# Two matmuls of a windowed attention stage contract over 64 rows instead of 128

## The chip, the cores and the metric

One core of a Trainium2 chip runs the whole program. The metric is the device time of one execution in microseconds (us), given as the median of several runs. Next to it stands the span of one profiled execution, from its first to its last instruction. Engines are named as the profile does: PE (TensorE matmuls), PEld (TensorE weight loads, which overlap PE), DVE (VectorE), ACT (ScalarE), POOL (GpSimd), SP (SyncE, which issues the transfers).

## The reference

Eight sequences of 512 tokens with 128 features go through a layer norm. The result feeds two branches, whose product is added to the input:

```
xn = _layernorm(x, axis=-1)
s = _L0_attn_ref(xn, Wq, Wk, Wv, Wo)      # 16 heads of 8, each query sees its last 64 keys
g = _silu(_L0_ffn_ref(xn, ...))           # 16 experts (4 chosen) and a shared one
x = x + s * g
```

The attention part, which the change touches, is for each head `softmax(q k^T / sqrt(8))` over a window of 64 keys that ends at the query's own position, times `v`, and then the output projection.

## The kernel before, in words

The first half of the program (up to about 286 us) does the norm, the projections of q, k and v, the routing and the expert layers. The second half is the attention over blocks: 8 sequences ("batches", index b) of 8 blocks of 64 queries (index k), 64 steps in all, with the 16 heads in two halves (h) of 8. A block of 64 queries sees 128 keys. One PSUM bank holds the scores of one half block as 128 keys x (8 heads x 64 queries); four banks (`SBANKS`) go round, so that each half block finds its bank again two steps later.

PE runs an order written out by hand in `step` (lines 1160 and on). In the step of block k it issues:

- `scores` for block k (line 1087): for each half h it waits until the bank is free (`prob_ok`, the exponentials of the half block that had it two steps ago), then writes the window mask as one matmul (L1098: weights `mask_t` or `mask_first`, moving `ident_q`, 512 columns, contracted over 128 rows), and adds 8 score matmuls (L1100: contracted over `ROWS` = 48 rows, 64 columns each).
- `values` for block k-3: 16 matmuls of 50 columns (L1132, L1133), contracted over 128 keys.
- `shift` for block k-1 (line 1109): it waits for `nm_ok` (the negated maxima) and adds them to the scores that stand in PSUM: 2 halves x 16 matmuls of 32 columns (L1114: weights `head_row`, moving `nm`, contracted over 128 rows). After each half `shift_ok` is counted, for which ACT's exponential waits.
- in even steps `project_out` (L1143, two instructions), in odd steps `tokens_back` (L1147, one); then `rows_transpose` (L1138) and `max_transpose` (L1107), which turns the row maxima of block k.

DVE does per step: two `row_max` (L866, on the scores of block k), a reciprocal and a sum (L890, L894) and `normalise` (L901) for block k-3, and for block k `minus_max` (L873, waits for `max_transpose`), `max_high` (L879) and `max_low` (L883, which frees the shift of the next step), with `gated` (L909) or `residual` (L914) between. ACT does per step two exponentials (L629, the reader of the shifted scores), two small copies (L646) and two casts (L636). POOL does two subtractions (L504), which `values` waits for two steps later. SP issues transfers that none of the changed lines touches.

What lies in the rows that the change leaves out: `mask_t` and `mask_first` are set to zero as a whole and then filled in rows 0 to 63 only; `ident_q` is zero with ones where row and query agree, in rows 0 to 63; `head_row` is zero with ones in rows 0 to 31 and 32 to 63; `nm` is zero as a whole, and rows 0 to 63 are written in each step. So rows 64 to 127 add zeros to every sum. `BLK` is 64 and `HALF_ROWS` is 32.

Of the kernel before, what the change touches and what calls it, by code (L numbers as in the profile page):

```python
# [34 lines left out]
BLK = WINDOW  # L35
BLOCKS = SEQ // BLK
HALVES = 2
HB = BLOCKS * HALVES
POS = HEADS // HALVES
HALF_ROWS = 2 * HEADS  # L40
# [14 lines left out]
SBANKS = 4  # L55
# [7 lines left out]
def build(nc, x, wq, wk, wv, wo, gate_k, gate_b, w_gate, w_up, w_down, sw_gate, sw_up, sw_down, out):  # L63
# [8 lines left out]
    with ctx:  # L72
        def sb(name, shape, dt):
            return ctx.enter_context(nc.sbuf_tensor(name, shape, dt))
# [4 lines left out]
        def wait(eng, s, v):  # L79

            if isinstance(v, int) and v <= 0:
                return
            eng.wait_ge(s, v)
# [24 lines left out]
        ident_q = sb("ident_q", [P, POS, BLK], bf16)  # L108
        head_row = sb("head_row", [P, HALF_ROWS, P], bf16)
# [50 lines left out]
        nm = [sb(f"nm{p}", [P, BLK // 2], bf16) for p in range(2)]  # L160
# [16 lines left out]
        ps_s, ps_pv, ps_o, ps_mx = bank[0:SBANKS], bank[4:6], bank[6], bank[7]  # L177
# [774 lines left out]
        def _(pe):  # L952
            mm = nc.tensor.matmul
# [9 lines left out]
            for n in range(4):  # L963
                last = nc.tensor.transpose(ps_y[:, n * D:(n + 1) * D], w_raw[:, n, :], ident[:, :])
# [120 lines left out]
            def heads(h):  # L1085

                return [h * PAIRS + pr + other * (HEADS // 2) for pr in range(PAIRS) for other in range(2)]

            def scores(b, k):
                u, at = k // UNIT_BLOCKS, k % UNIT_BLOCKS * BLK  # L1090
                if k % UNIT_BLOCKS == 0:
                    pe.wait_ge(stack_in[u], 16 * STACK_LOADS * (b + 1))
                for h in range(HALVES):
                    n = (b * BLOCKS + k) * HALVES + h
                    wait(pe, prob_ok, n - SBANKS + 1)
                    dst = ps_s[(k * HALVES + h) % SBANKS]
                    mask = mask_first if k == 0 else mask_t
                    mm(dst[:, :], mask[:, :], ident_q[:, :, :].rearrange("r h q -> r (h q)"), start=True, stop=True)  # L1098
                    for pos, head in enumerate(heads(h)):
                        last = mm(dst[:, pos * BLK:(pos + 1) * BLK], k_stack[u][0:ROWS, head, at:at + 2 * BLK],  # L1100
                                  q_stack[u][0:ROWS, head, at:at + BLK], start=False, stop=True, skip_group_check=True)
                    last.then_inc(score_ok, 1)
# [6 lines left out]
            def shift(j, k):  # L1109
                pe.wait_ge(nm_ok, j + 1)  # L1110
                for h in range(HALVES):
                    for row in range(2 * POS):
                        cols = slice(row * BLK // 2, (row + 1) * BLK // 2)
                        last = mm(ps_s[(k * HALVES + h) % SBANKS][:, cols], head_row[:, h * 2 * POS + row, :], nm[k % 2][:, :],  # L1114
                                  start=False, stop=True, skip_group_check=True)
                    last.then_inc(shift_ok, 1)

# [32 lines left out]
            for k in range(DOWN_LAG):  # L1150
                if k == DOWN_LAG - 1:
                    pe.wait_ge(hid_ok, ALL_CHUNKS)
                    pe.wait_ge(const_ok, 4)
                    scores(0, 0)
                down(ALL_CHUNKS - DOWN_LAG + k)

            def step(b, k, first=False, tail=False):
                j = b * BLOCKS + k

                def has(lag):  # L1160
                    return not (first and k < lag) and not (tail and k >= lag)
                if not tail and not (first and k == 0):
                    scores(b, k)
                if has(PV_LAG):
                    values(b if k >= PV_LAG else b - 1, (k - PV_LAG) % BLOCKS, j - PV_LAG)
                if has(1):
                    shift(j - 1, k - 1)
                if first and k == OUT_LAG:
                    pe.wait_ge(g_ok, BATCH)
                if has(OUT_LAG):  # L1170
                    out_b, t = b if k >= OUT_LAG else b - 1, (k - OUT_LAG) % BLOCKS // 2
                    if k % 2 == 0:
                        project_out(out_b, t)
                    else:
                        tokens_back(out_b, t)
                if has(O_LAG):
                    rows_transpose(j - O_LAG, (k - O_LAG) % 2)
                if not tail:
                    max_transpose(j, k)
# [28 lines left out]
```

## Time and profile before

| what | before |
|---|---|
| median of 3 runs | 491.42 us (487.61 to 493.28) |
| the profiled execution: its time | 493.64 us |
| the profiled execution: its span | 491.8 us |
| mean granted TensorE clock over the span | 0.947 |
| instructions | 15597, of them 5468 matmuls and as many weight loads |

The profiled execution's time is 1.8 us above its span: that much lies around the instructions. Busy times are sums of the recorded durations; matmuls are pipelined and the ends of their records are modelled, so a PE that is shown busy may still be waiting for its pipeline. The starts of records are the better guide on PE.

### The profile page before, as it was taken

The page shows a single profiled execution, that of the slowest core. Times are in us where ns is not written, and L with a number is a line of the kernel's source. Part 1 is how long each engine was busy: PE and PEld are TensorE (multiplying, and loading weights), DVE is VectorE, ACT ScalarE, POOL GpSimd, SP SyncE. Part 2 cuts the span into 40 slices and gives each one's busy share as a digit, 9 for nine tenths or more (in the row PEclk, how much of TensorE's full clock was granted, in tenths as well). Part 3 has the DMA queues.
Part 4 walks back from the last instruction along what each step waited for, and adds up shares of the span by engine and source line. Part 5 has one row for each costly group of instructions (what it writes and reads, how often), then busy time and mean ns, then how long its engine had stood idle before and what let it go on. Part 6 is the DMA issues. An engine that isn't in the chain of part 4 may idle for free.

```text
span 491.8 us, 15597 instructions
## 1 busy us (share of the span) xinstructions
PE 435.0 (88%) x5468; PEld 327.5 (67%) x5468; DVE 369.2 (75%) x945; ACT 293.6 (60%) x621; POOL 315.2 (64%) x285
## 2 busy tenths in 40 slices
PE   2826697978799999999999879899999999999994
PEld 1715476756577777777777547677777777777773
DVE  5896775477954656556555749879999999999994
ACT  4232222543455565656565637768888888878783
POOL 6852833543698765656657436757777777777773
PEclk9999978997899999999999959979999999999996
DMA  7944000003333243347633844718383738473500
GB/s 182 216 106 129 1 0 3 0 16 99 85 94 107 67 133 97 103 106 161 185 99 102 168 66 91 141 42 165 67 158 73 157 75 157 75 156 76 116 11 23
DMA packets 59745, 48.09 MB, mean 98 GB/s; under 512 B 16320, under 2 KB 56128, under 8 KB 58176
## 3 DMA queue, kind: packets, MB, share of 16 engines
q1 hardware_dynamic: 59712, 47.68, 43.6%
q8 instruction: 17, 0.28, 0.3%
q14 instruction: 16, 0.13, 0.1%
HBM read 24.85 MB, written 22.81 MB: 97 GB/s over the span
## 4 chain that ended last, share of the span: by engine, by line
PE 64%; DVE 5%; SPq 4%; POOL 4%; issue 2%; DMA 2%; ACT 1%; POOLq 0%; ACTq 0%; DVEq 0%
PE bank L1114 10%; PE bank L1100 9%; PE bank L957 8%; PE bank L1098 8%; PE bank L958 8%; PE bank L959 8%; PE bank L1132 4%; PE bank L1133 3%; PE bank L1143 2%; DMA q_stack<-q_scr 2%; PE bank L1048 2%; POOL h_lo L471 2%; SPq L291 2%; PE bank L1138 1%; PE bank L1107 1%
## 5 line engine op out<-in xcount | busy, mean ns | idle before, releaser
L471 POOL TENSOR_TENSOR h_lo<-hid,h_hi 128x512 fp32r<-128x512 f32 x72 | 93.1, 1296 | 87.9 <-ACT h_hi L601 87.4
L846 DVE TENSOR_TENSOR sil<-sil,bank 128x512 f32<-128x512 f32 x64 | 44.0, 687 | 68.0 <-PE bank L959 52.1
L504 POOL TENSOR_TENSOR work<-hid,work 128x512 f16<-128x512 f32 x64 | 72.8, 1158 | 34.1 <-ACT work L636 33.6
L504 POOL TENSOR_TENSOR work<-sil,work 128x512 f16<-128x512 f32 x64 | 72.8, 1158 | 33.1 <-ACT work L636 33.1
L866 DVE TRANSPOSE_TENSOR_REDUCE mx<-bank 128x16 f32<-128x512 f32 x128 | 84.7, 697 | 12.0 <-PE bank L1100 8.8
L596 ACT ACTIVATE sil<-bank 128x512 f32<-128x512 f32 x72 | 43.1, 598 | 58.3 <-PE bank L959 57.6
L1114 PE MATMUL bank<-nm,head_row 128*128 128x32 bf16 x2048 | 61.2, 177 | 0.1
L1114 PEld LDWEIGHTS bank<-nm,head_row 128*128 128x128 bf16 x2048 | 56.1, 96 | 0.3 <-DVE nm L883 0.2
L601 ACT CAST h_hi<-hid 128x512 fp32r<-128x512 f32 x72 | 44.1, 612 | 11.5 <-DVE hid L849 5.8
L629 ACT ACTIVATE hid<-bank 128x512 f32<-128x512 f32 x64 | 34.7, 595 | 25.3 <-PE bank L1114 21.3
L1098 PE MATMUL bank<-ident_q,mask_t 128*128 128x512 bf16 x112 | 45.6, 407 | 4.8 <-DMA q_stack<-q_scr 4.7
L849 DVE TENSOR_TENSOR hid<-sil,bank 128x512 f32<-128x512 f32 x64 | 44.0, 687 | 5.0 <-PE bank L1048 2.8
L629 ACT ACTIVATE sil<-bank 128x512 f32<-128x512 f32 x64 | 34.7, 595 | 19.6 <-PE bank L1114 17.6
L1132 PE MATMUL bank<-v_win,work 128*128 128x50 bf16 x512 | 36.7, 188 | 3.3 <-POOL work L504 2.5
L957 PE MATMUL bank<-h_hi,dn_hi 128*128 128x512 f32 x72 | 37.4, 519 | 1.4 <-POOL h_lo L471 1.4
L636 ACT CAST work<-hid 128x512 f16<-128x512 f32 x64 | 36.4, 616 | 0.8
L636 ACT CAST work<-sil 128x512 f16<-128x512 f32 x64 | 36.4, 616 | 0.7
L1133 PE MATMUL bank<-v_win,work 128*128 128x50 bf16 x512 | 35.9, 185 | 0.2 <-issue 0.2
L1132 PEld LDWEIGHTS bank<-v_win,work 128*128 128x128 f16 x512 | 29.4, 97 | 7.3 <-ACT work L646 3.2
L1100 PEld LDWEIGHTS bank<-q_stack,shared 48*128 48x128 bf16 x512 | 19.6, 98 | 18.3 <-issue 18.3
L894 DVE TENSOR_REDUCE o_sum<-bank 128x128 f32<-128x384 f32 x64 | 31.6, 494 | 0.0
L1133 PEld LDWEIGHTS bank<-v_win,work 128*128 128x128 f16 x512 | 30.2, 97 | 0.3 <-issue 0.3
(200 smaller groups left out, 1099.8 us busy)
## 6 DMA issues: line engine op xcount, KB each, us to landing
v_win<-v_scr SPq DMA_DIRECT2D x16, 400.0 KB, 3.2
q_scr<-qk_part SPq DMA_DIRECT2D x96, 64.0 KB, 2.0
q_stack<-q_scr SPq DMA_DIRECT2D x16, 384.0 KB, 7.3
k_scr<-qk_part SPq DMA_DIRECT2D x48, 80.0 KB, 2.1
k_stack<-k_scr SPq DMA_DIRECT2D x8, 480.0 KB, 5.8
shared<-k_scr SPq DMA_DIRECT2D x8, 480.0 KB, 5.8
v_scr<-v_tok SPq DMA_DIRECT2D x16, 200.0 KB, 2.2
k_scr<-qk_part SPq DMA_DIRECT2D x48, 64.0 KB, 2.0
```

The lines of the kernel that those rows point to most:

```text
L471: nc.gpsimd.tensor_tensor(h_lo[h][:, :], hid[h][:, :], h_hi[h][:, :].bitcast(f32), ALU.subtract).then_inc(hlo_ok, 1)
L504: nc.gpsimd.tensor_tensor(p_lo[k], prob[k][:, :], p_hi[k], ALU.subtract).then_inc(plo_ok, 1)
L601: nc.scalar.copy(h_hi[c % HBUFS][:, :], hid[c % HBUFS][:, :]).then_inc(hhi_ok, 1)
L629: nc.scalar.activation(prob[at][:, :], ps_s[at][:, :], ACT.Exp).then_inc(prob_ok, 1)
L636: nc.scalar.copy(p_hi[at], prob[at][:, :]).then_inc(phi_ok, 1)
L866: nc.vector.tensor_reduce(mx[k % 2][:, h * 2 * POS:(h + 1) * 2 * POS], ps_s[(k * HALVES + h) % SBANKS][:, :].rearrange("p (n q) -> p n q", ...
L957: mm(dst, a_hi, b_hi, start=start, stop=False)
L1098: mm(dst[:, :], mask[:, :], ident_q[:, :, :].rearrange("r h q -> r (h q)"), start=True, stop=True)
L1100: last = mm(dst[:, pos * BLK:(pos + 1) * BLK], k_stack[u][0:ROWS, head, at:at + 2 * BLK], q_stack[u][0:ROWS, head, at:at + BLK], start=Fal ...
L1114: last = mm(ps_s[(k * HALVES + h) % SBANKS][:, cols], head_row[:, h * 2 * POS + row, :], nm[k % 2][:, :], start=False, stop=True, skip_gro ...
L1132: mm(dst, p_hi[at][:, cols], v, start=True, stop=False)
L1133: last = mm(dst, p_lo[at][:, cols], v, start=False, stop=True)
```

## The change

Both matmuls read only partitions 0 to 63 of their two operands. Nothing else is edited: as many instructions, the same columns, the same order, waits and counts.

```diff
@@ scores
-                    mm(dst[:, :], mask[:, :], ident_q[:, :, :].rearrange("r h q -> r (h q)"), start=True, stop=True)
+                    mm(dst[:, :], mask[0:BLK, :], ident_q[0:BLK, :, :].rearrange("r h q -> r (h q)"), start=True, stop=True)
@@ shift
-                        last = mm(ps_s[(k * HALVES + h) % SBANKS][:, cols], head_row[:, h * 2 * POS + row, :], nm[k % 2][:, :],
+                        last = mm(ps_s[(k * HALVES + h) % SBANKS][:, cols], head_row[0:2 * HALF_ROWS, h * 2 * POS + row, :], nm[k % 2][0:2 * HALF_ROWS, :],
                                   start=False, stop=True, skip_group_check=True)
```

## Rows read from the trace of the kernel before

**Rows 1.** The page, part 1: busy time, share of the span, instructions.

```profile
PE 435.0 (88%) x5468; PEld 327.5 (67%) x5468; DVE 369.2 (75%) x945; ACT 293.6 (60%) x621; POOL 315.2 (64%) x285
```

**Rows 2.** Windows, core 0: stretch, then busy PE, PEld, DVE, ACT, POOL; PEclk; DMA.

```profile
440.00:460.00 20.00, 19.72 (x450) 14.87 (x445) 19.27 (x59) 16.02 (x38) 14.99 (x14) 1.00 0.56 110
```

**Rows 3.** The chain that ended last, in order of time: start, us, engine, line.

```profile
334.75 0.79 PE bank L1114 x32
...
473.85 0.79 PE bank L1114 x32
```

**Rows 4.** Timeline of PE, two steps: start, us, engine, line, operation, tiles, shapes, count.

```profile
388.49 0.39 PE L1098 MATMUL bank<-ident_q,mask_t 128*128 128x512 bf16 x1
388.81 0.40 PE L1100 MATMUL bank<-q_stack,k_stack 48*128 48x64 bf16 x8
...
389.80 0.20 PE L1132 MATMUL bank<-v_win,work 128*128 128x50 bf16 x1
...
390.22 0.95 PE L1114 MATMUL bank<-nm,head_row 128*128 128x32 bf16 x32
391.02 0.31 PE L1147 MATMUL bank<-ident,work 128*128 128x128 f32 x1
...
391.28 0.28 PE L1107 MATMUL bank<-ident,mx 128*32 128x128 f32 x1
391.54 0.39 PE L1098 MATMUL bank<-ident_q,mask_t 128*128 128x512 bf16 x1
...
394.08 0.47 PE L1143 MATMUL bank<-work,wo_t 128*128 128x128 f32 x2
...
394.49 0.27 PE L1107 MATMUL bank<-ident,mx 128*32 128x128 f32 x1
394.60 0.39 PE L1098 MATMUL bank<-ident_q,mask_t 128*128 128x512 bf16 x1
```

**Rows 5.** Timeline of weight loads (PEld), same steps; in brackets idle before, and releaser.

```profile
388.80 0.29 PEld L1100 LDWEIGHTS bank<-q_stack,k_stack 48*128 48x128 bf16 x8 [0.23 <-issue]
...
391.54 0.10 PEld L1098 LDWEIGHTS bank<-ident_q,mask_t 128*128 128x128 bf16 x1 [0.17 <-ACT sil L629]
```

**Rows 6.** Timeline of ACT, same steps: the exponentials.

```profile
390.89 1.09 ACT L629 ACTIVATE sil<-bank 128x512 f32<-128x512 f32 x2 [0.51 <-PE bank L1114]
```

**Rows 7.** Timeline of PE in the expert layers, around a matmul over 80 rows.

```profile
201.44 0.40 PE L958 MATMUL bank<-xt_lo,up_hi 128*128 128x512 f32 x1
201.68 0.40 PE L959 MATMUL bank<-xt_hi,up_lo 128*128 128x512 f32 x1
201.92 0.39 PE L1048 MATMUL bank<-c_part,expert_row 80*128 80x512 bf16 x1
...
202.38 0.40 PE L958 MATMUL bank<-xt_lo,wt_hi 128*128 128x512 f32 x1
```

**Rows 8.** Timeline of DVE, the same two steps of attention.

```profile
386.85 1.31 DVE L866 TRANSPOSE_TENSOR_REDUCE mx<-bank 128x16 f32<-128x512 f32 x2
...
388.69 0.28 DVE L873 TENSOR_REDUCE nm_f<-bank 32x32 f32<-32x128 f32 x1
...
389.91 1.31 DVE L866 TRANSPOSE_TENSOR_REDUCE mx<-bank 128x16 f32<-128x512 f32 x2
...
391.70 0.26 DVE L873 TENSOR_REDUCE nm_f<-bank 32x32 f32<-32x128 f32 x1
391.89 0.55 DVE L901 TENSOR_TENSOR o_norm<-o_sum,o_rec 128x128 f32<-128x128 f32 x1
...
392.96 1.31 DVE L866 TRANSPOSE_TENSOR_REDUCE mx<-bank 128x16 f32<-128x512 f32 x2
```

**Rows 9.** Timeline of DVE at the first step of a later batch.

```profile
407.54 0.27 DVE L901 TENSOR_TENSOR o_norm<-o_sum,o_rec 128x128 f32<-128x128 f32 x1
```

**Rows 10.** Timeline of POOL, around Rows 8 and Rows 9.

```profile
390.02 2.27 POOL L504 TENSOR_TENSOR work<-hid,work 128x512 f16<-128x512 f32 x2 [0.78 <-ACT work L636]
...
405.30 2.27 POOL L504 TENSOR_TENSOR work<-sil,work 128x512 f16<-128x512 f32 x2 [0.78 <-ACT work L636]
```

## The prediction

> **What bounds the kernel now.** I read the page first: PE is the busiest engine, 88% of the span against 75% for DVE [rows 1]. Shares over the whole span mix stages, so the next view was the busy time by stretch. Both changed lines run only in the attention part, and there PE is busy 19.72 of 20 us and DVE 19.27, at full clock [rows 2]: two engines without visible idle time, and the question is which one makes the other wait. The chain of work that ended last answers it in part: between the first and the last row shown it consists of the `shift` matmuls, 46 pieces from 334.75 to 473.85, one per step, and a mask at each turn of the batch loop [rows 3]; the distance is 139.1 us over 45 steps, 3.09 us each with the turns of the loop over batches.
>
> The timelines of one odd and one even step then give the parts. On PE a step runs from mask to mask: 388.49 to 391.54 is 3.05 us (odd, with `tokens_back`), 391.54 to 394.60 is 3.06 us (even, with `project_out`) [rows 4]. In the odd step the weight load of the next mask stands idle for 0.17 us until ACT's exponential has freed the bank [rows 5]; the mask then comes 0.26 us after `max_transpose`, where in the even step it comes after 0.11 [rows 4]. So PE has 0.15 us of slack in odd steps and none in even ones.
>
> The wait closes a cycle: mask to first shift, 388.49 to 390.22, is 1.73 us; first shift to the exponential, 390.22 to 390.89, is 0.67; exponential to the mask that waits for it, 390.89 to 391.54, is 0.65 [rows 4, 6]. The sum is the odd step's 3.05 us. DVE runs its own list beside it: 386.85 to 389.91 is 3.06 us, 389.91 to 392.96 is 3.05 [rows 8]. It waits only in the even step: there `minus_max` starts 1.84 us after `row_max`, in the odd step 1.79 [rows 8]. So without PE, DVE's two steps would take 6.06 us, against the 6.11 that they take (388.49 to 394.60 [rows 4]).
>
> **What the change does to a mask or a shift matmul by itself: nothing.** The count and the columns stay. The shift's 32 matmuls go out in 0.80 us (390.22 to 391.02 [rows 4]), 25 ns each, and the score matmuls, over 48 rows and with twice the columns, hold 28 ns each (eight loads in 0.29 us, of which the last lasts about 0.10, so seven distances in 0.19 [rows 5]). Fewer rows do not lengthen the pace, and nothing here says that they shorten it.
>
> **What it does to the boundaries.** Between mask and scores PE stops. Two matmuls of 512 columns in sequence stand 0.24 us apart (201.44 to 201.68 [rows 7]), but the first score matmul comes 0.32 us after the mask [rows 4], and its weights are not loaded ahead: 0.23 us idle before the load, put down to no other engine [rows 5]. From the first mask to the first `values` matmul it takes 1.31 us (388.49 to 389.80 [rows 4]); two masks at 0.24 and 16 scores at 0.028 make 0.93; the other 0.38 us are four boundaries: mask to scores, scores to mask, mask to scores, scores to values. That is 0.10 us for each crossing between 128 and 48 rows. The matmul over 80 rows in the expert layers pays none of it: three distances from 201.68 to 202.38 take 0.70 us, 0.23 each [rows 7]. So what costs seems to be crossing between a full array and one of at most 64 rows, not any difference in rows.
>
> The Trainium skill, TensorEngine Tiling (Array Packing), section Key Properties, says that a change of the tiling mode drains the engine, and that a change of tile alone doesn't. The four crossings of 0.10 us in this trace agree with that rule [rows 4].
>
> After the change mask (64 rows) and scores (48) are alike, and three crossings go: 0.30 us. Shift is now unlike its neighbours, and three crossings come: values to shift, shift to `project_out` or `tokens_back`, and `max_transpose` to mask. No row shows these three; the nearest are the four of above, and I take 0.10 each. Bounds: 0.07 if short matmuls drain faster (nothing excludes a gain), 0.16 if the drain after the fp32 transposes is dearer, or exposes more of their weight loads than it does now. Scores to values stays. So PE's own sum per step does not change; what changes is where its stops lie:
>
> - Even step: 3.06 - 0.30 + 0.30 = 3.06 us, as now.
> - Odd step: 3.05 less the slack of 0.15 is 2.90 us of work, and 2.90 - 0.30 + 0.30 = 2.90. It can be used if the cycle through the exponential allows it: 1.73 - 0.30 + 0.10 (the crossing to shift) + 0.67 + 0.65 = 2.85 us. It does, by 0.05.
> - By PE, two steps then take 5.96 instead of 6.11 us: 0.075 us per step.
>
> **What is late next: DVE.** Its two steps want 6.06 us, which is 0.025 us per step less than now. Part of that is not its own: `normalise` takes 0.55 us while POOL's two subtractions run (390.02 to 392.29), and 0.27 us in a step where they are just about over (405.30 to 407.57) [rows 8, 9, 10]. When DVE is what PE waits for, shift follows `max_low` without delay, exponentials, casts and POOL's work move earlier against DVE's list, and `normalise` meets less of POOL. So the gain lies between 0.025 (DVE as it is) and 0.075 us per step (PE's limit). Nothing tells me which end is nearer, and I take the middle, 0.05.
>
> The other effects are small. `max_transpose` comes 0.10 us earlier after its mask (-0.30 + 0.10 + 0.10), so the engine that waits for it, DVE, loses nothing. Behind the crossing to shift wait ACT's exponentials; it is in the cycle above. No transfer, queue or wait is moved. At the seven turns of the batch loop the extra time is the loop's and stays.
>
> **The sum.** The steps of batches 1 to 7 are 56; those of batch 0 run partly without `values`, at changing clock and beside loads, and I count nothing for them. 56 x 0.05 = 2.8 us. The profiled execution's span goes from 491.8 to 489.0 us, its time from 493.6 to 490.8. The profiled execution lies 2.2 us above the median of the runs shown, 491.42, so the median goes to 488.6 us, 0.6% less. The case's own bounds: 56 x 0.025 = 1.4 to 56 x 0.075 = 4.2 us, so 487.2 to 490.0.
>
> **The rivals.**
>
> *Same total, no gain (0.20).* PE makes as many crossings as before, four per step, and DVE is already the bound, with its wait of 0.05 us only moved. For it: both engines are full [rows 2], and the even step has no slack. Against it: the odd step's 0.15 us of idle time before the mask [rows 4, 5]. Time 491.4 us. By the rule cited above, counted without regard to place, the same comes out: as many changes of mode, as many drains, no gain.
>
> *Dearer crossings (0.13).* The three new ones sit beside fp32 transposes and beside matmuls of 25 ns, whose loads are now hidden. Each ns that a new crossing costs above 100 adds six to two steps; at 0.125 us the gain of 0.15 is gone, at 0.16 two steps take 5.96 + 6 x 0.06 = 6.32, 0.105 us per step more than now, 5.9 us in 56 steps: 497.3 us. From 0.154 us on it is over 1% slower.
>
> *Any difference in rows counts (0.09).* If 64 against 48 rows is a crossing too, none of the four goes and three come. Even step 3.36 us, odd step 2.90 + 0.30 = 3.20: 6.56 against 6.11 in two steps, 0.22 us per step, 12.6 us: 504.0. The undisturbed matmul over 80 rows [rows 7] speaks against it.
>
> *More than the forecast (0.10).* The new crossings cost 0.07 and `normalise` gets clear of POOL, up to 0.28 us per step for DVE [rows 8, 9]. PE's two steps fall to 5.96 - 6 x 0.03 = 5.78, and PE rather than DVE sets them: 0.165 us per step at best, 9.2 us; half of it, 4.6 us, is likelier, which gives 486.8, and the end of it 482.2.
>
> **How the numbers follow.** The forecast has 0.48. A measurement of this kernel tells a change of about 1% (4.9 us) from none. Faster than that: most of the last rival and a little of the forecast with the runs' own spread, 0.15. Slower: the rows rival, 0.09, and the part of the dearer crossings past 0.154 us, with the spread 0.10: together 0.19. The rest, 0.66, is within 1%. The runs shown spread 3.8 us below and 1.9 above their median; the low end is 488.6 less 4.6, 484.0, the high end the dearer crossings at 0.16, 497.0, which leaves out the rows rival and the ends of the others.
>
> **What would show it.** In the profile after: the weight loads of the first score matmuls no longer idle 0.23 us, mask to `values` near 0.93 + 0.10 = 1.03 us instead of 1.31; the first shift matmul some 0.13 us after the last of `values` instead of 0.025, and the first transpose or projection likewise after the last shift; the odd step shorter than the even one, or both near 3.0 us with PE waiting for `nm` before shift (then DVE is the bound). I am wrong if mask to `values` keeps its 1.31 us, if a new crossing shows well above 0.10, or if the step stays at 3.06 while DVE shows idle time.

## The result, and the profile after

The changed kernel takes 572.3 us (median of 10 runs) where the kernel before takes 490.6 beside it: 1.167 times as long, interval 1.163 to 1.171. One of the ten took 630.6 us at a mean granted clock of 0.584, where the others stand at 0.70 to 0.71, and the ratio leaves it out. The forecast was 488.6 us, with a range of 484.0 to 497.0. The number and the order of the instructions are the same on every engine, so the time has to come from what each of them takes or waits for.

The page after, part 1 and the line of part 2 with the granted TensorE clock in tenths (to set beside [rows 1]):

```profile
PE 518.4 (91%) x5468; PEld 388.7 (68%) x5468; DVE 375.0 (66%) x945; ACT 297.3 (52%) x621; POOL 314.7 (55%) x285
...
PEclk9758779898999999999755555555555555555555
```

PE's busy time grows by 83 us with as many matmuls; that of DVE, ACT and POOL hardly moves. The clock line says why: from the 21st slice on it stands at 5, which is 1.2 GHz instead of 2.4, and stays there for the rest of the span. More closely, the clock falls at 277 us. The windows of the attention part (columns as in [rows 2]):

```profile
270.00:277.00 7.00, 6.23 (x122) 4.32 (x119) 5.34 (x13) 5.27 (x9) 2.04 (x3) 0.99 0.76 190
280.00:300.00 20.00, 16.64 (x265) 12.12 (x262) 11.72 (x35) 9.60 (x22) 8.71 (x8) 0.50 0.37 67
...
440.00:460.00 20.00, 20.00 (x326) 15.24 (x324) 13.56 (x39) 10.82 (x26) 10.41 (x10) 0.50 0.37 73
```

The last row answers to [rows 2]: PE shows itself busy for all of the 20 us, gets through 326 matmuls instead of 450, and DVE is busy for 13.56 us instead of 19.27. The chain that ended last, two shifts that stand eight steps apart:

```profile
340.45 0.96 PE bank L1114 x32
...
376.88 0.96 PE bank L1114 x32
```

That is 36.43 us per batch, where eight steps at the 3.09 us of [rows 3] make 24.7. Six batches at 11.7 us more are 70 us; batch 1 adds 8. That makes the 78 us by which the two profiled executions differ (spans of 570.3 and 491.8 us). Where the steps spend it is seen on PE's timeline of one odd step (columns as in [rows 4]):

```profile
433.56 0.60 PE L1098 MATMUL bank<-ident_q,mask_t 64*128 64x512 bf16 x1
433.96 0.63 PE L1100 MATMUL bank<-q_stack,shared 48*128 48x64 bf16 x8
...
436.16 1.03 PE L1114 MATMUL bank<-nm,head_row 64*128 64x32 bf16 x32
437.13 0.47 PE L1147 MATMUL bank<-ident,work 128*128 128x128 f32 x1
...
437.61 0.42 PE L1107 MATMUL bank<-ident,mx 128*32 128x128 f32 x1
437.96 0.60 PE L1098 MATMUL bank<-ident_q,mask_t 64*128 64x512 bf16 x1
```

The step takes 4.40 us. The longest matmul, the mask, takes 0.40 us to the first score, which in a kernel at 2.4 GHz takes 0.23 (below). DVE, which was nearly full, now waits for PE in every step; the waits of that stretch say so (engine, line, released by: us in total, times, longest):

```profile
DVE nm_f L873 <- PE bank L1107: 56.1, 46, 1.4
```

So PE alone bounds the attention part now, at half its clock.

### The profile page after: what moved, and what is told of

It is laid out like the page before. It is cut to its first block, busy times and chain, and to the rows that moved or that the text cites. A ratio compares the mean times of both kernels' runs of the same rounds, so it can differ in the third digit from the quotient of the medians.

```text
span 570.3 us, 15597 instructions
## 1 busy us (share of the span) xinstructions
PE 518.4 (91%) x5468; PEld 388.7 (68%) x5468; DVE 375.0 (66%) x945; ACT 297.3 (52%) x621; POOL 314.7 (55%) x285
## 4 chain that ended last, share of the span: by engine, by line
PE 75%; DVE 11%; SPq 5%; POOL 3%; DMA 3%; issue 2%; ACT 1%; POOLq 0%; ACTq 0%; DVEq 0%
PE bank L1114 10%; PE bank L1098 10%; PE bank L1100 9%; PE bank L957 8%; PE bank L958 8%; PE bank L959 8%; PE bank L1132 5%; PE bank L1143 4%; PE bank L1133 4%; PE bank L1138 2%; PE bank L1107 2%; PE bank L1147 2%; PE bank L1048 2%; DMA q_stack<-q_scr 2%; POOL h_lo L471 1%
## 5 line engine op out<-in xcount | busy, mean ns | idle before, releaser
L1098 PE MATMUL bank<-ident_q,mask_t 64*128 64x512 bf16 x112 | 67.1, 599 | 3.4 <-DMA q_stack<-q_scr 3.4
L873 DVE TENSOR_REDUCE nm_f<-bank 32x32 f32<-32x128 f32 x64 | 17.8, 279 | 73.9 <-PE bank L1107 73.9
L1114 PE MATMUL bank<-nm,head_row 64*128 64x32 bf16 x2048 | 65.9, 184 | 0.0
L1114 PEld LDWEIGHTS bank<-nm,head_row 64*128 64x128 bf16 x2048 | 59.3, 101 | 4.3
L1132 PE MATMUL bank<-v_win,work 128*128 128x50 bf16 x512 | 51.7, 218 | 2.2 <-POOL work L504 1.3
L1133 PE MATMUL bank<-v_win,work 128*128 128x50 bf16 x512 | 51.4, 218 | 0.0
L1132 PEld LDWEIGHTS bank<-v_win,work 128*128 128x128 f16 x512 | 43.1, 117 | 9.1 <-ACT work L646 2.8
L1100 PEld LDWEIGHTS bank<-q_stack,shared 48*128 48x128 bf16 x512 | 36.9, 129 | 17.9 <-issue 17.9
L1100 PEld LDWEIGHTS bank<-q_stack,k_stack 48*128 48x128 bf16 x512 | 35.5, 126 | 16.8 <-issue 16.1
L1133 PEld LDWEIGHTS bank<-v_win,work 128*128 128x128 f16 x512 | 44.7, 120 | 0.0
L1100 PE MATMUL bank<-q_stack,shared 48*128 48x64 bf16 x512 | 40.4, 240 | 0.0
L1100 PE MATMUL bank<-q_stack,k_stack 48*128 48x64 bf16 x512 | 38.9, 236 | 0.0
```

The costliest lines, as they stand in the source:

```text
L1098: mm(dst[:, :], mask[0:BLK, :], ident_q[0:BLK, :, :].rearrange("r h q -> r (h q)"), start=True, stop=True)
L1132: mm(dst, p_hi[at][:, cols], v, start=True, stop=False)
L1133: last = mm(dst, p_lo[at][:, cols], v, start=False, stop=True)
```

## The experiments

In the diffs, `m` and `s` stand for the rows of mask and shift; the changed kernel has 64 and 64. Time of the kernel before beside the runs: 489.5 to 492.4 us.

**Each half of the change alone, and fewer rows without a moved crossing.** Two things differ between the kernels: the rows that the matmuls fill, and where PE crosses between full arrays and those of at most 64 rows. The first four runs part them.

```diff
-   mm(dst[:, :], mask[:, :], ident_q[:, :, :]...)
+   mm(dst[:, :], mask[0:m, :], ident_q[0:m, :, :]...)
-   head_row[:, ..., :], nm[k % 2][:, :]
+   head_row[0:s, ..., :], nm[k % 2][0:s, :]
    # e1: m=64, s=128   e2: m=128, s=64   e3: m=80, s=80   e4: m=96, s=96
```

Mask alone: 

> Only the mask contracts over 64 rows; shift keeps 128. Three theories of why the clock stayed at 1.2 GHz in the attention part of the changed kernel. ROWS: it is the number of rows that the matmuls fill. Then half of the change may keep the clock or lose it; if it loses it, the steps go from 3.09 us to about 4.3 and the time to about 555 to 570 us. CROSSINGS: it is where PE stops to cross between a full array and one of at most 64 rows (after shift and before the next mask). Here two crossings are left per step (max_transpose to mask, scores to values) instead of four, so the clock should stay at 2.4 GHz and the time be 486 to 491 us. CHANCE: the clock only fell before the attention began, as it also did before, and did not happen to come back: then this kernel's clock returns as in the kernel before, 486 to 491 us.

Shift alone: 

> Only shift contracts over 64 rows; the mask keeps 128. Six crossings per step instead of four. CROSSINGS: the clock is lost, steps of about 4.7 us, 575 to 590 us. ROWS: as many columns lose rows as in the run with the mask alone (2 x 512 against 32 x 32 per step), so the clock does the same in both. If the clock stays at 2.4 GHz, two more crossings of 0.10 us make steps of about 3.2 us and 495 to 499 us.

Both over 80 rows: 

> Mask and shift both contract over 80 rows, which the expert layers' 80-row matmul shows to cross nothing towards full ones: the crossings are those of the kernel before, only rows go. CROSSINGS: 2.4 GHz as before, 489 to 493 us. ROWS: fewer rows than 128, so the clock should again stay at 1.2 GHz in the attention: steps of about 4.5 us and some 570 us.

Both over 96 rows: 

> Mask and shift both contract over 96 rows, crossings as before. CROSSINGS: 489 to 493 us at 2.4 GHz. ROWS: between the kernel before and the run with 80 rows: if rows decide, the clock returns later than in the kernel before or not at all, 495 to 570 us.

Measured: mask alone 483.6 us, shift alone 583.1 (the clock lost and six crossings paid), both over 80 rows 573.0 (two executions each), both over 96 rows 487.1 (one execution). One window of each in steady state, of the run over 80 rows and then of the one over 96:

```profile
440.00:460.00 20.00, 20.00 (x307) 13.99 (x304) 13.37 (x40) 11.73 (x29) 9.38 (x9) 0.50 0.34 71
```

```profile
440.00:460.00 20.00, 19.72 (x443) 14.79 (x439) 19.26 (x59) 16.39 (x40) 14.96 (x14) 1.00 0.43 96
```

Over 80 rows every crossing is where the kernel before has it, and the clock is lost all the same. The crossings theory falls; it is the rows. They hold zeros in both operands (rows 64 to 127 of `nm`, `head_row`, `ident_q` and the masks): in this kernel leaving out zeros costs the clock. The mask alone, with two crossings fewer, gets its clock back, at 306 us, and shift alone does not: that the two count alike, as ROWS had it for the shift run, falls too. That the mask alone is faster than the kernel before is told by its repeated run, below; here the interval of the ratio, 0.964 to 1.010, still holds 1.

**Which of the two matmuls it is.**

> Shift over 80 rows, mask over 128; no crossing is moved. If shift's rows are what the clock hangs on: 1.2 GHz through the attention, 565 to 575 us. If mask and shift count alike: the clock comes back, later than before, 488 to 500 us.

> Mask over 80 rows, shift over 128; no crossing is moved, so the steps stay at 3.06 us at full clock: 488 to 496 us if the clock comes back as with the mask over 64 rows; 565 to 575 us if that came from its fewer crossings and not from shift's rows.

Measured, one execution each: 519.0 us with shift over 80 rows, which neither of its two forecasts had, and 496.0 with the mask over 80, the upper end of its first. Two windows of the run with shift over 80 rows:

```profile
340.00:380.00 40.00, 40.00 (x620) 28.66 (x618) 27.03 (x79) 22.26 (x53) 19.84 (x18) 0.50 0.44 87
400.00:440.00 40.00, 39.43 (x897) 29.93 (x894) 38.47 (x118) 32.47 (x78) 29.17 (x27) 1.00 0.60 118
```

The clock fell at 280 us, stayed down for 109 us, came back at 389 and then stayed up to 505 us, with the same program in every step. With the mask over 80 rows the clock fell twice and came back twice, at 299 and 333 us (in the kernel before at 296 and 327). So shift's rows weigh more than the mask's, though both stream 1024 columns per step; shift has 32 weight loads for them and the mask two, but whether that is the reason was not tried. And the two windows above, of one and the same loop, at 1.2 and at 2.4 GHz, say that it is not the steady loop alone that decides.

**Does a clock that is up come down over 64 rows, or does one that is down not come up?**

```diff
-   scores(b, k)
+   scores(b, k, P if first else 64)            # e5: batch 0 full;  e15: if first or k < 4;  e17: if first or k < 1
-   shift(j - 1, k - 1)
+   shift(j - 1, k - 1, P if first else 64)
```

> Batch 0 runs with mask and shift over 128 rows, batches 1 to 7 (the loop) over 64 rows each, as in the changed kernel. RAMP: the rows only matter while the clock has to come back from 1.2 GHz; it comes back in batch 0 and stays at 2.4 GHz in the loop. Then the steps show what the forecast was about: 2.96 to 3.03 us, 23.9 to 24.5 us per batch, 484 to 490 us. STEADY: the rows of the loop hold the clock down by themselves: it comes back in batch 0, falls again in batch 1 and stays down; 36.4 us per batch and 555 to 568 us.

The two executions took 568.0 (the profiled one) and 520.9 us; the second lies between the two forecasts. The windows of the first steps over 64 rows in the profiled one, and the matmul that ends a stop of PE:

```profile
301.50:307.40 5.90, 5.90 (x140) 4.81 (x139) 5.76 (x19) 5.00 (x13) 4.60 (x5) 1.00 0.59 114
307.40:313.40 6.00, 4.91 (x106) 3.79 (x105) 5.68 (x18) 4.41 (x11) 4.43 (x5) 1.00 0.81 158
313.40:320.00 6.60, 6.60 (x111) 4.93 (x108) 3.90 (x11) 3.64 (x9) 3.08 (x3) 0.50 0.77 123
```

```profile
313.06 0.20 PE L1133 MATMUL bank<-v_win,work 128*128 128x50 bf16 x1 [1.09 <-issue]
```

The steps over 64 rows start at 2.4 GHz and hold it; then PE stops for 1.09 us in the first pass of its loop, waiting for nothing that the profile shows, the clock falls right behind it, at 313.4 us, and does not come back. The other execution has a higher mean clock (0.822 against 0.747), so there it was up for longer; its trace was not kept. The kernel before has a stop in the first pass too, two steps later:

```profile
318.99 0.21 PE L1100 MATMUL bank<-q_stack,shared 48*128 48x64 bf16 x2 [1.27 <-issue]
```

Its clock falls behind that stop, at 320.3 us, and is back at 327.2. To take the stop away I wrote the loop out.

> As the run with batch 0 over 128 rows and the rest over 64, but PE's loop over batches 1 to 7 is written out, so that the stop of 1.1 us in the first pass of the loop, after which the clock fell there, and the turns of the loop should go. FALLS BY A STOP: without a stop the clock stays at 2.4 GHz over 64 rows too: about 3.03 us per step, 24.2 us per batch, 478 to 486 us. FALLS BY ITSELF: the clock goes down in the loop all the same and stays: 520 to 566 us.

> The kernel before with PE's loop written out, to set beside it: steps of 3.06 us without turns, 24.5 us per batch, 484 to 489 us, clock as before but without the fall at the loop's first pass.

The edit failed at its aim: 564.2 us, and 505.2 for the kernel before with its loop written out. The stops became longer instead (one of 3.12 us, during which the clock fell at 313 us and stayed down; in the written-out kernel before the clock fell five times ahead of its last steps, and each time was back within 7 us).

```profile
315.04 0.20 PE L1133 MATMUL bank<-v_win,work 128*128 128x50 bf16 x1 [3.12 <-issue]
```

So the steps over 64 rows were set behind some over 128 within the loop instead.

> In the loop steps 0 to 3 of each batch run over 128 rows and steps 4 to 7 over 64 (mask and shift both); batch 0 over 128. HOLDS: over 64 rows a clock that is up stays up, and the steps over 128 bring it back after a stop: from batch 2 or 3 on all steps near 3.05 us, 486 to 496 us. SINKS: four steps over 64 rows are enough to lose it, in every batch: part of each batch at 4.4 to 4.7 us per step, 510 to 560 us.

> As the run with half of the loop's steps over 64 rows, but only step 0 of each batch over 128 and seven of eight over 64. HOLDS: a clock that is up stays up over 21 us of steps over 64 rows; where it has fallen it stays down for long. So either near 485 to 490 us throughout, or a stretch at 1.2 GHz and then 2.4 to the end. SINKS: the clock falls within the seven steps with PE busy: 540 to 568 us.

Four of eight steps over 64 rows: 491.9 us; the clock fell once more in the first pass, at 318 us, was back at 332 and then stayed, as HOLDS had it. Seven of eight: 487.6 us in the profiled execution, 506.0 in another, at a mean clock of 0.868, whose trace was not kept. In the profiled one the clock came back at 298 us, in batch 0, and stayed to 472. A window of it, and the masks that begin two batches one after the other:

```profile
400.00:440.00 40.00, 39.72 (x929) 31.90 (x928) 38.15 (x118) 32.94 (x79) 29.61 (x27) 1.00 0.66 130
```

```profile
350.26 0.39 PE L1098 MATMUL bank<-ident_q,mask_first 128*128 128x512 bf16 x1 [0.32 <-ACT sil L629]
...
374.66 0.39 PE L1098 MATMUL bank<-ident_q,mask_first 128*128 128x512 bf16 x1 [0.29 <-ACT sil L629]
```

Seven steps in a row over 64 rows, seven times over, kept a clock that was up. But in this trace PE never waits for longer than 0.42 us after batch 0: the stop of the first pass is missing, and whether the clock would have outlived it is not shown. What steps that are all over 64 rows did in no kept trace is bring back a clock that had fallen: it stayed down for some 250 us and more in the changed kernel and in the two runs with batch 0 alone over 128 rows.

**The stop in batch 0.** In the kernels so far PE waits some 3 to 5 us after the fourth step of batch 0 for operands. In the kernel before the clock falls in this stop, at 282.8 us (its attention begins with the first mask at 271.3 us, and not at 286 as the description of the kernel has it). In the changed kernel the same stop is

```profile
283.90 0.61 PE L1098 MATMUL bank<-ident_q,mask_t 64*128 64x512 bf16 x1 [3.36 <-DMA q_stack<-q_scr]
```

It begins at 280.5 us, and the clock is down since 277: there the stop is not what starts it. The next two runs take it away by issuing the load earlier.

```diff
     def parts_out(b):
         ...
+        if b == BATCH - 1:
+            sp.wait_ge(up_ok, ALL_CHUNKS)
+            load_stack(0, 1, None)
         sp.wait_ge(part3_ok[1], b + 1)
     ...
-    sp.wait_ge(up_ok, ALL_CHUNKS)
-    load_stack(0, 1, None)
```

Changed kernel: 

> The changed kernel, with one edit ahead of the attention: the transfers that fill the second half of batch 0's operands are issued some 8 us earlier (before SP's last 12 writes of k and 7 of v), so that PE's stop of 7 us in the fourth step of batch 0 should shrink to 2 us or less. FALLS BY A STOP: the clock is still at 2.4 GHz after that step, falls at a later stop of PE (the first pass of the loop, about 305 to 312 us) and does not come back: 530 to 560 us. FALLS BY ITSELF: the clock falls within the steps of batch 0 with PE busy, 560 to 568 us.

Kernel before: 

> The kernel before with the earlier transfers alone, to set beside the two others: 5 us of stop and 3 to 4 steps at 1.2 GHz (1.1 us each) are won, 478 to 485 us.

Measured 568.9 and 481.3 us. The windows of that stretch, changed kernel and then kernel before, both with the earlier load:

```profile
268.00:275.00 7.00, 6.40 (x82) 4.11 (x80) 4.46 (x9) 3.16 (x5) 2.99 (x3) 1.00 0.90 143
275.00:285.00 10.00, 9.48 (x182) 7.30 (x183) 8.32 (x21) 6.03 (x13) 6.79 (x6) 0.65 0.72 190
```

```profile
268.00:275.00 7.00, 6.97 (x102) 4.23 (x102) 4.63 (x12) 3.99 (x6) 1.79 (x2) 1.00 0.99 192
275.00:285.00 10.00, 9.65 (x235) 7.04 (x230) 8.68 (x25) 7.34 (x16) 7.69 (x8) 1.00 0.53 131
```

The kernel before kept its clock through batch 0. The changed one lost it at 278 us though the wait had gone, and ended 1 us above the range of FALLS BY ITSELF. PE still waited for DVE twice in these first steps, which have no `values` yet, 0.34 and 0.38 us. Such waits don't explain the fall: with both matmuls over 80 rows PE is as busy in its first steps as in the kernel before. The windows from the first mask on, first of the run over 80 rows, then of the kernel before up to its stop:

```profile
271.60:279.80 8.20, 8.11 (x134) 5.00 (x133) 5.69 (x14) 5.15 (x9) 3.04 (x3) 1.00 0.73 181
279.80:283.00 3.20, 3.20 (x66) 2.30 (x62) 2.51 (x6) 1.54 (x4) 2.47 (x3) 0.50 1.00 138
```

```profile
271.10:281.50 10.40, 10.31 (x193) 6.77 (x191) 7.87 (x19) 6.52 (x11) 4.92 (x5) 1.00 0.81 175
```

Each has 0.09 us of idle time on PE; the run over 80 rows loses its clock at 279.8 us, the kernel before keeps it until it stops. Over 96 rows the clock fell in these steps too, at 275 us, but it was back at 296, and after that it stayed. So the rows bear on both, the fall in the first steps and the return.

**Is there a version that beats both?** The mask alone, once more; with batch 0 at 128 rows; with the earlier load; with both; and the reverse of the change, scores over 80 rows so that no crossing is left.

> The mask alone over 64 rows in all batches, again, beside the run that keeps batch 0 at 128: 481 to 486 us, 23.8 us per batch.

> Only the mask over 64 rows, and that in batches 1 to 7; batch 0 over 128. In the run with the mask alone the clock came back after 27 us in the attention part, before after 14. If the rows of batch 0 set when it comes back, it does so some 7 to 13 us earlier, at 1.5 us saved per step: 2 to 5 us less than the mask alone, 479 to 482 us. If the difference was chance, as the mask alone, 482 to 485 us.

> The mask alone over 64 rows, with the same earlier transfers. If the stop of 7 us sends the clock down, it stays up here through batch 0: 5 us of stop and about 5 steps at 1.2 GHz (1.4 us each) are won, 468 to 476 us. If only the stop goes and the clock falls anyway: 476 to 480 us.

> The earlier transfers, mask over 128 rows in batch 0 and over 64 in the loop, shift over 128 throughout: the candidate for the fastest. With 128 rows in batch 0 and the earlier transfers the clock stayed up through batch 0 (23.8 us); with the mask over 64 rows the loop takes 23.8 us per batch. If both add up: some 3 us less than the mask alone with earlier transfers, 472 to 477 us. If the clock falls in the loop's first pass and comes back later over fewer rows: 476 to 481 us.

```diff
-   k_stack[u][0:ROWS, head, at:at + 2 * BLK], q_stack[u][0:ROWS, head, at:at + BLK]
+   k_stack[u][0:80, head, at:at + 2 * BLK], q_stack[u][0:80, head, at:at + BLK]
    # e7; and DVE fills the two stacks with zeros once, SP's loads wait for it
```

> The other way round: mask and shift stay at 128 rows, and the score matmuls contract over 80 rows (rows 48 to 79 zeroed once, 4 fills on DVE), so that no crossing is left in a step. CROSSINGS cost 0.10 us each: PE's step falls by 0.40 us and DVE with its 2.9 to 3.0 us becomes the bound: 23.5 to 24.0 us per batch as with the mask alone, and, since no rows are lost, a clock that comes back at least as early as before: 476 to 484 us. If the stops between mask and scores had another cause than the crossing, they stay: 490 to 496 us.

| kernel | us | ratio to before (95% interval) |
|---|---|---|
| mask over 64 rows | 481.6 | 0.985 (0.973 to 0.996) |
| the same, batch 0 over 128 | 484.5 | 0.991 (0.986 to 0.995) |
| mask over 64 rows, earlier load | 478.8 | 0.980 (0.971 to 0.989) |
| the same, batch 0 over 128 | 480.6 | 0.984 (0.974 to 0.993) |
| kernel before, earlier load | 481.3 | 0.982 (0.975 to 0.988) |
| scores over 80 rows | 488.7 | 0.997 (0.991 to 1.002) |

The mask over 64 rows with the earlier load has the lowest time, but the intervals of the first five overlap, that of the kernel before with the earlier load among them: which of them is fastest is not shown, and batch 0 at 128 rows won nothing that shows. The earlier load won less with the mask over 64 rows than its first forecast, and the clock fell there too, at 275 us. The last run missed its range of 476 to 484 us: its fills on DVE put the start of its attention some 6 us later (first mask at 277.2 us, before at 271.3; ahead of the expert layers PE waits 9.2 us for DVE, before 3.0), which ate most of what its steps won. Its timeline shows the crossings gone:

```profile
404.03 0.38 PE L1108 MATMUL bank<-ident_q,mask_t 128*128 128x512 bf16 x1
...
404.93 0.19 PE L1142 MATMUL bank<-v_win,work 128*128 128x50 bf16 x1
```

First mask to `values` is 0.90 us instead of 1.31 [rows 4]: four crossings, 0.10 us each.

In the repeated run of the mask alone, a step on PE and what `max_transpose` (L1107) waited for (us, times) show who bounds it:

```profile
401.13 0.39 PE L1098 MATMUL bank<-ident_q,mask_t 64*128 64x512 bf16 x1
...
403.99 0.39 PE L1098 MATMUL bank<-ident_q,mask_t 64*128 64x512 bf16 x1
```

```profile
  DVE mx L866: 8.8, 33
```

The step is 2.86 us, and PE waits for DVE's row maxima in 33 of 43 steps. So I expect little from removing more crossings there; it was not tried.

## Why the prediction was wrong, step by step

The step that failed is the one headed "What the change does to a mask or shift matmul by itself: nothing". It looked at the pace of the matmuls, and took the clock for given: "at full clock", read from [rows 2], stood as a fact of the stage and not as something that the changed lines hold up. The sum names the changing clock of batch 0 and counts nothing for it, without asking whether fewer rows move it. No rival had it either. The runs put in its place: in the changed kernel the clock falls at 277 us, at the start of the attention, and where shift runs over 64 rows in every step that follows, it comes back in no kept trace once it has fallen (over 80 rows it took 109 us). The price is 11.7 us per batch, some 80 us.

The row that should have raised the question was on the page of the kernel before:

```profile
PEclk9999978997899999999999959979999999999996
```

There, too, the clock falls in the attention part, to 1.2 GHz at 283 and at 320 us, and returns, at 296 and 327 us. Nothing in the prediction asks what brings it back.

The rest can be checked at 2.4 GHz in the run with batch 0 over 128 rows, whose first steps of batch 1 are the changed kernel's steps:

```profile
304.37 0.27 PE L1107 MATMUL bank<-ident,mx 128*32 128x128 f32 x1
304.57 0.39 PE L1098 MATMUL bank<-ident_q,mask_t 64*128 64x512 bf16 x1
304.80 0.40 PE L1100 MATMUL bank<-q_stack,k_stack 48*128 48x64 bf16 x8
...
305.58 0.20 PE L1132 MATMUL bank<-v_win,work 128*128 128x50 bf16 x1
...
305.98 0.18 PE L1133 MATMUL bank<-v_win,work 128*128 128x50 bf16 x1
306.09 0.96 PE L1114 MATMUL bank<-nm,head_row 64*128 64x32 bf16 x32
306.99 0.33 PE L1147 MATMUL bank<-ident,work 128*128 128x128 f32 x1
...
310.61 0.39 PE L1098 MATMUL bank<-ident_q,mask_t 64*128 64x512 bf16 x1
```

- *Three crossings go.* Right. Mask to first score 0.23 us instead of 0.32, mask to `values` 1.01 us; 1.03 was forecast.
- *Three come, 0.10 us each.* Right. The last of `values` to shift takes 0.11 us (305.98 to 306.09), where 0.025 was without a stop; `max_transpose` to mask takes 0.20 us, where 0.11 is without a stop [rows 4]; shift to the next matmul 0.90 us (306.09 to 306.99) instead of 0.80. These numbers agree with the rule that was cited there, that a change of the tiling mode drains the engine (the Trainium skill, TensorEngine Tiling (Array Packing), section Key Properties).
- *Two steps take 6.06 us with DVE as it is, 5.96 by PE.* Here 6.04 (304.57 to 310.61). With seven of eight steps over 64 rows a batch takes 24.40 us (350.26 to 374.66) from such a mask to the next; in the kernel before it takes 24.76 (379.32 to 404.08 in its chain). That is 0.36 us in seven steps, 0.05 each, the value that was taken. It was the middle of two ends with nothing to tell them apart, so the agreement has luck in it; the reason given does show: `normalise` takes 0.44 us on average there, 0.49 in the kernel before.
- *The rivals.* "Any difference in rows counts" and "dearer crossings" fall by the same rows: 64 to 48 costs no stop, and the new crossings cost what the old ones did. At 2.4 GHz there is a gain, which "same total" denied, and none of the 0.165 us per step that "more than the forecast" had at best.
- *The range.* It was built from the prices of crossings alone, so it was narrow around the wrong thing. (Its upper end, 497.0, is the 497.3 of the dearer crossings, written 0.3 too low.)

The Trainium skill's page TensorE: Matmul & The Clock Gate, Part 1, tells of the clock's two levels and says that activity releases the throttle. This trace shows the two levels (PEclk 0.50 and 1.00 above); PE's busy time in the profile, 20.00 of 20 us at 0.50, did not tell whether the clock would be granted.

What stays open: why rows of zeros bear on the clock at all, why shift's weigh more than the mask's, and whether a loop wholly over 64 rows would keep its clock to the end if nothing stopped PE. At most seven such steps in a row were seen to keep it.

## What to carry to other kernels

Before narrowing the contraction of a matmul on a busy PE, ask what happens to its clock: here rows of zeros cost no time in the array, and leaving them out cost half the clock. Price crossings between full arrays and those of at most 64 rows where they stand (0.10 us each here). Here the rows of the mask, which sits beside the narrow scores, could go (0.985 of the time), and those of shift could not (1.19). Try each half of such a change alone, and look at the granted clock by stretch before any other number.

## What the runs showed of the hardware that was not expected

- Leaving out rows that hold only zeros in both operands changed the clock: with shift and mask over 96 rows it came back at 296 us, as with 128, and over 80 and over 64 rows it stayed at 1.2 GHz to the end.
- A PE that is shown busy without a gap stood at 1.2 GHz for 272 us (284 to 556 us in the changed kernel).
- The same loop ran at either level: 620 matmuls in 40 us at 0.50 and 897 at 1.00, in one execution, with no change in the program between.
- Writing PE's loop out did not remove its stops but made them longer: 3.12 us against 1.09 with batch 0 over 128 rows.
